# Early norms nine lags apart, the last unit's high bond in a ring slot, one block for the gate pass, low bond issued by GpSimd

## The diff under test

The four early norms start at slot 31 and lie 9 slots apart (before: 39 and 6), have two sets of buffers, and each uses one PSUM bank for both of its intermediate results, in turn banks 1 and 0. ScalarE's square comes four slots after the centring instead of one. The high bond logits of the last unit are read at slot 60 into a ring slot that is no longer used; before they were read into `wpart` after the slots. The low bond logits of the last unit are issued by GpSimd instead of SyncE. The orders of TensorE, ScalarE and VectorE after the slots are changed, the last maximum is split so that only 8 windows are left after the last combination, and the gate pass of batches 4 to 7 stands at the end of the attention block, where each centring waits for the add that it needs.

```diff
-NEXT = dict(centre=39, square=40, sums=41, guard=46, root=47, diag=49, spread=46, scale=52)
-NEXT_EVERY, EARLY = 6, 4
+NEXT = dict(centre=31, square=35, sums=36, guard=42, root=43, diag=44, spread=45, scale=51)
+NEXT_EVERY, EARLY = 9, 4
...
 class EarlyNorm:
     def centre(self, pe, b):
-        if b:
-            pe.wait_ge(self.guarded, b)
+        if b >= 2:
+            pe.wait_ge(self.scaled, b - 1)
...
 # TensorE, after the slots (i: inputs, r: recur)
             early_norm.spread_out(pe, BU - 1)
+            weigh(before, 0..3)
             gate_pass.inputs(pe, 0, 0)
-            weigh(before, 0..3)
-            pe.wait_ge(early_norm.scaled, BU)
-            i(0,1) r(0,0) r(0,1) project(before, 0), (before, 1) i(1,0) r(1,0) i(1,1) r(1,1)
+            r(0,0) project(before, 0), (before, 1)
+            pe.wait_ge(early_norm.scaled, BU)
+            i(0,1) r(0,1) i(1,0) r(1,0) i(1,1) r(1,1)
             weigh(before, 4..7) i(2,0) r(2,0) i(2,1) r(2,1) project(before, 2), (before, 3)
-            i(3,0) i(3,1) turn(LAST_UNIT, 0..15) r(3,0) r(3,1) turn(LAST_UNIT, 16..31)
+            turn(LAST_UNIT, 0..7) i(3,0) r(3,0) i(3,1) r(3,1) turn(LAST_UNIT, 8..31)
             weigh(LAST_UNIT, 0..7) project(LAST_UNIT, 0..3)
+            gate_pass.open_tensor(pe, lambda n: pe.wait_ge(added, 4 * LAST_UNIT + n))
+            for b in range(EARLY, B):
+                gate_pass.turn_tensor(pe, b)
...
 # ScalarE: T = tanh(LAST_UNIT, k), G = gate_pass.tanh(b, k)
-            T0 T1 G00 G01 T2 G10 T3 G11 T4 G20 T5 G21 T6 T7
+            T0 T1 T2 T3 G00 G01 T4 T5 T6 G10 G11 T7 G20 G21
...
 # VectorE, after the slots
-            stage 14, early scale 2, turn_out 10 11, guard 3, stage 15, turn_out 12..15, diag 3, start_states
-            early scale 3, scale(before 0, 1), products(0,0) (0,1), combine 0 1, add(before 0, 1), products(1,0)
-            combine 2, products(1,1), combine 3, maximum 0 1, scale(before 2, 3), combine 4, products(2,0)
-            combine 5, products(2,1), combine 6 7, add(before 2, 3), maximum 2 3, last_shift 0..3
+            stage 14, turn_out 10 11, stage 15, turn_out 12, early scale 2, guard 3, turn_out 13, diag 3
+            turn_out 14 15, start_states, combine 0 1, early scale 3, combine 2 3, scale(before 0, 1)
+            maximum 0, products(0,0) (0,1), maximum 1, combine 4, add(before 0, 1), combine 5 6
+            products(1,0) (1,1), last_low_maximum 0 1, scale(before 2, 3), combine 7, last_maxima
+            last_shift 0, add(before 2), last_shift 1, add(before 3), last_shift 2 3, products(2,0) (2,1)
...
+# GpSimd, after the slots
+            for k in range(2):
+                pool.wait_ge(written[k], 16 * LQ * NQ // 2 * UNITS)
+            pool.wait_ge(turned, 16 * LAST_UNIT)
+            for b in range(BU):
+                src = logit_dram[LAST_UNIT, 2 * HU * b:2 * HU * b + HU, :, 0:W // 2, :]
+                pool.dma_start(wpart[32 * b:32 * b + 32, 0:W // 2, :],
+                               src.rearrange("h c w i -> (h c) w i")).then_inc(last_bond_back, 16)
...
 # SyncE
+                    if now == LAST_UNIT and s == BOND_HIGH:    # 60
+                        quads_written(LAST_UNIT, NQ // 2)
+                        sp.wait_ge(reduced, free_lag + 1)
+                        read_bond(LAST_UNIT, 0)
...
-            softmax(LAST_UNIT, READ_BOND[0])
             softmax(LAST_UNIT, READ_LOW)
-            softmax(LAST_UNIT, READ_BOND[1])
...
-def first_gates(m, gate_pass): ...
```

More of the change, by code:

```diff
@@ L66 @@
 VALUES_OUT = [s + 4 for s in VALUES]
-LATE_PACK, PREPARE = 30, 42
-NEXT = dict(centre=39, square=40, sums=41, guard=46, root=47, diag=49, spread=46, scale=52)
-NEXT_EVERY, EARLY = 6, 4
+LATE_PACK, PREPARE, BOND_HIGH = 30, 42, 60
+NEXT = dict(centre=31, square=35, sums=36, guard=42, root=43, diag=44, spread=45, scale=51)
+NEXT_EVERY, EARLY = 9, 4
 BY_SCALAR = range(1, 16, 2)
@@ L259, in program @@
         ff = FeedForwardBuffers(common)
-        early_norm_buffers = {"square": [attn[:, 0, :]], "diagonal": [scratch(T, "beside_late_pack")],
-                              "small": [scratch(8, "beside_late_pack")]}
+        early_norm_buffers = {"square": [attn[:, 0, :], attn[:, 0, :]],
+                              "diagonal": [scratch(T, "beside_late_pack"), attn[:, 1, :]],
+                              "small": [scratch(8, "beside_late_pack") for _ in range(2)]}
         early_norm = EarlyNorm(dict(common, buffers=early_norm_buffers), "early_norm",
-                               lambda b: psum[:, 0, :], lambda b: psum[:, 1, :], 1)
+                               lambda b: psum[:, 1 - b % 2, :])
         gate_pass = GatePass(common, ff, "ffn1", ff.state, EARLY, early_norm, (2, 0))
         attention(nc, sem, dict(locals()))
-        first_gates(common, gate_pass)
         output_norm_and_mix(common, ff)
@@ L345, with __init__ @@
 class EarlyNorm(Norm):
-    def __init__(self, common, tag, x_bank, y_bank, depth):
-        Norm.__init__(self, common, tag, x_bank, y_bank, depth)
+    def __init__(self, common, tag, bank):
+        Norm.__init__(self, common, tag, bank, bank, 2)
         self.moved = common["sem"](tag + "_moved")
     def centre(self, pe, b):
-        if b:
-            pe.wait_ge(self.guarded, b)
+        if b >= 2:
+            pe.wait_ge(self.scaled, b - 1)
         Norm.centre(self, pe, b)
@@ L365, in sums @@
         for k in range(T // 128):
-            mm = pe.matmul(self.x_bank(b)[:, k:k + 1], self.set("square", b)[:, k * 128:(k + 1) * 128],
+            mm = pe.matmul(self.y_bank(b)[:, k:k + 1], self.set("square", b)[:, k * 128:(k + 1) * 128],
                            self.m["col"]("mean_w")[:, 0:1], start=True, stop=True)
         mm.then_inc(self.summed, 1)
[L370 to L378, removed]
     def scale(self, dve, b):
@@ L408, in attention @@
     bond_back = [sem("bond_of_high_windows"), sem("bond_of_low_windows")]
+    last_bond_back = sem("last_bond_of_low_windows")
     x_back = sem("late_x_loaded_again")
@@ L453, in flat @@
         return t3.rearrange("p a b -> p (a b)")
+    free_lag = SLOTS * UNITS - RING
+    last_bond = flat(diff[:, free_lag % RING, :, :]).rearrange("p (w i) -> p w i", i=W)
     def maxima(v):
@@ L611, in produce @@
                             if b == 0:
-                                pe.wait_ge(exped, 2 * u)
+                                pe.wait_ge(combined, PIECES * u)
                                 pe.wait_ge(added, 4 * HG)
+                            if b == 1:
+                                pe.wait_ge(shifted, 4 * u)
                             early_norm.centre(pe, b)
@@ L629, in _ @@
             early_norm.spread_out(pe, BU - 1)
+            for half in range(4):
+                weigh(before, half)
             pe.wait_ge(diff_by_vector, SLOTS * UNITS)
@@ L632, in _ @@
             gate_pass.inputs(pe, 0, 0)
-            for half in range(4):
-                weigh(before, half)
+            gate_pass.recur(pe, 0, 0)
+            project(before, 0)
+            project(before, 1)
             pe.wait_ge(early_norm.scaled, BU)
             gate_pass.inputs(pe, 0, 1)
-            gate_pass.recur(pe, 0, 0)
             gate_pass.recur(pe, 0, 1)
[L639 to L644, removed]
+            for k in range(2):
+                gate_pass.inputs(pe, 1, k)
+                gate_pass.recur(pe, 1, k)
             for half in range(4, 8):
                 weigh(before, half)
[L647 to L650, removed]
+            for k in range(2):
+                gate_pass.inputs(pe, 2, k)
+                gate_pass.recur(pe, 2, k)
             project(before, 2)
             project(before, 3)
-            gate_pass.inputs(pe, 3, 0)
-            gate_pass.inputs(pe, 3, 1)
-            for h in range(16):
+            for h in range(8):
                 turn(LAST_UNIT, h)
-            gate_pass.recur(pe, 3, 0)
-            gate_pass.recur(pe, 3, 1)
-            for h in range(16, 32):
+            for k in range(2):
+                gate_pass.inputs(pe, 3, k)
+                gate_pass.recur(pe, 3, k)
+            for h in range(8, 32):
                 turn(LAST_UNIT, h)
@@ L715, in _ @@
                     act.activation(v, v, ACT.Gelu, bias=posb[:, s:s + 1]).then_inc(gelu_done, 1)
-            tanh(LAST_UNIT, 0)
-            tanh(LAST_UNIT, 1)
+            for k in range(4):
+                tanh(LAST_UNIT, k)
             gate_pass.tanh(act, 0, 0)
             gate_pass.tanh(act, 0, 1)
-            tanh(LAST_UNIT, 2)
+            for k in range(4, 7):
+                tanh(LAST_UNIT, k)
             gate_pass.tanh(act, 1, 0)
-            tanh(LAST_UNIT, 3)
             gate_pass.tanh(act, 1, 1)
-            tanh(LAST_UNIT, 4)
+            tanh(LAST_UNIT, 7)
             gate_pass.tanh(act, 2, 0)
-            tanh(LAST_UNIT, 5)
             gate_pass.tanh(act, 2, 1)
-            tanh(LAST_UNIT, 6)
-            tanh(LAST_UNIT, 7)
             for n in range(4):
@@ L737, in _ @@
                 last_turn_out(g)
```

(90 more changed lines are left out.)

## The program it belongs to

```python
x = x + attn_a(layernorm(x)); x = x + ffn(layernorm(x)); x = x + attn_b(layernorm(x)); x = x + ffn(layernorm(x))

# attn_a: 16 heads, 64 lags; per head and query t, lag window w
strain = disp_win - disp[:, :, :, None, :]
fused = strain @ strain_fused_w.T + strain_fused_b        # first half: bond, second half: damage
bond_logits = gelu(bond_feats + pos_feat) @ bond_out_w.T
damage = sigmoid(gelu(damage_feats) @ damage_out_w.T + damage_out_b)
weights = softmax(where(cmask, bond_logits - damage * 10.0, -inf))
out = einsum('bhtw,bhtwd->bhtd', weights, val_win) @ c_proj_w.T

# ffn: the state c runs over the first axis (8 batches b), each step (512, 128)
ft = sigmoid(xt @ wf.T + c @ uf.T + bf); it = sigmoid(xt @ wi.T + c @ ui.T + bi)
gt = tanh(xt @ wc.T + c @ uc.T + bc);    c = ft * c + it * gt
h = tanh(x @ wo.T + c_final @ uo.T + bo)
```

## The kernel as it stood

| | before |
|---|---|
| median of 3 runs | 1480.9 us (1479.92 to 1483.24) |
| profiled execution, own time | 1487.15 us |
| its span | 1485.3 us |
| busy PE, DVE, ACT, POOL | 1113.9, 1224.1, 1152.8, 1153.5 us |
| slots of attention | up to 1124 us of the span |
| attention block after the slots | 1124 to 1203 us |
| first_gates | 1203 to 1239 us |

### One profiled run, no edit

How to read it: one execution, slowest core, us unless ns; L and a number is a source line. 1 busy time by engine, 2 the same in 40 slices (tenths; PEclk the granted TensorE clock), 3 DMA queues, 4 the chain that set the end, 5 groups by cost and what they waited for, 6 DMA issues and landing times. The chain is left out here.

```text
span 1485.3 us, 20966 instructions
## 1 busy us (share of the span) xinstructions
PE 1113.9 (75%) x7974; PEld 458.5 (31%) x7974; DVE 1224.1 (82%) x1377; ACT 1152.8 (78%) x875; POOL 1153.5 (78%) x606
## 2 busy tenths in 40 slices
PE   6677766787698669759866975987589788665598
PEld 3223200233133223213321321332136664232285
DVE  6666879898898989899898989989985833899644
ACT  2678899999999999999999999999864423533143
POOL 6899999899999999999999999999880002565210
PEclk8799998899899989989998999999889899876699
DMA  2233451143235114413511442162134000000001
GB/s 82 36 62 62 92 121 45 37 110 73 48 65 122 45 36 97 90 45 86 136 46 29 98 91 50 37 153 66 26 65 101 16 9 0 1 0 0 1 1 57
DMA packets 191604, 86.76 MB, mean 58 GB/s; under 512 B 177552, under 2 KB 178576, under 8 KB 188688
## 3 DMA queue, kind: packets, MB, share of 16 engines
q1 hardware_dynamic: 191504, 85.42, 25.9%
HBM read 45.26 MB, written 40.11 MB: 57 GB/s over the span
## 5 line engine op out<-in xcount | busy, mean ns | idle before, releaser
L951 POOL TENSOR_TENSOR diff<-table 128x976 f32<-128x976 f32 (+15 forms) x512 | 1033.6, 2069 | 53.0 <-PE psum L587 42.5
L715 ACT ACTIVATE diff<-diff,posb 128x1952 f32<-128x1952 f32 (+15 forms) x512 | 934.2, 1905 | 16.5 <-DVE diff L859 14.2
L587 PE MATMUL psum<-diff,outw 128*32 128x512 f32 (+15 forms) x4096 | 561.5, 624 | 194.5 <-ACT diff L715 194.1
L859 DVE TENSOR_TENSOR diff<-table,psum 128x976 f32<-128x976 f32 (+15 forms) x512 | 578.2, 1152 | 43.8 <-PE psum L587 43.6
L587 PEld LDWEIGHTS psum<-diff,outw 128*32 128x32 f32 x4096 | 84.5, 112 | 385.9 <-ACT diff L715 359.1
L504 PEld LDWEIGHTS psum<-weights,band 128*128 128x128 f32 x512 | 98.1, 237 | 196.1 <-issue 141.8
L320 POOL TENSOR_TENSOR diff<-diff,weights 128x4 f32<-128x4 f32 x24 | 29.3, 1223 | 164.3 <-DVE diff L315 164.3
L504 PE MATMUL psum<-weights,band 128*128 128x128 f32 x512 | 134.2, 358 | 30.1 <-DVE side L807 20.1
L746 DVE COPY stage<-psum 128x512 f32<-128x512 f32 x128 | 88.0, 687 | 25.3 <-PE psum L587 25.2
L807 DVE COPY side<-psum 128x512 f32<-128x512 f32 x112 | 76.2, 682 | 17.0 <-PE psum L504 17.0
L337 ACT COPY diff<-psum 128x512 f32<-128x512 f32 x24 | 14.1, 586 | 87.3 <-PE psum L332 87.3
(11 more groups left out here) (136 smaller groups left out, 1220.1 us busy)
## 6 DMA issues: line engine op xcount, KB each, us to landing
logit_scratch<-stage SPq DMA_DIRECT2D x512, 64.0 KB, 2.0
band<-logit_scratch SPq DMA_DIRECT2D x64, 256.0 KB, 5.1
table<-logit_scratch SPq DMA_DIRECT2D x32, 192.0 KB, 3.9
value_scratch<-side SPq DMA_DIRECT2D x64, 64.0 KB, 2.0
residual<-logit_scratch SPq DMA_DIRECT2D x16, 256.0 KB, 4.7
value<-value_scratch SPq DMA_DIRECT2D x8, 512.0 KB, 3.9
xn<-logit_scratch SPq DMA_DIRECT2D x16, 256.0 KB, 4.4
residual<-xT SPq DMA_DIRECT2D x2, 1024.0 KB, 7.9
```

Of the source, the lines that this page charges most:

```text
L587: mm = pe.matmul(logit_ps[32 * b:32 * b + 32, q % 2, t0:], outw[:, d, :], diff[:, (SLOTS * u + s) % RING, b, t0:], start=False, stop=(d == ...
L715: act.activation(v, v, ACT.Gelu, bias=posb[:, s:s + 1]).then_inc(gelu_done, 1)
L859: dve.tensor_tensor(diff[:, n % RING, 0:nb, t0:], table[:, u % 2, 0:nb, PAD + t0 - s:TP - s], own_ps[u % 2][:, :, t0:], ALU.subtract).then ...
L951: pool.tensor_tensor(diff[:, n % RING, nb:, t0:], table[:, u % 2, nb:, PAD + t0 - s:TP - s], table[:, u % 2, nb:, PAD + t0:], ALU.subtract ...
```

## On the chip

The edit saved 0.88% of the run time.

| | before | changed |
|---|---|---|
| median | 1480.82 us (4 runs, 1479.92 to 1483.24) | 1467.88 us (4 runs, 1467.21 to 1469.55) |
| ratio, 95% interval | | 0.9912 (0.9895 to 0.9929) |
| profiled execution, own time | 1487.15 us | 1467.68 us |
| its span | 1485.3 us | 1465.9 us |

A forecast was written before the change was run, and what follows sets the result against it. The prediction took VectorE to be full in the last of eight units, with ScalarE waiting on each early norm. It took 9 + 6 + 2 = 17 us off 1480.9, giving 1464 us, range 1456 to 1474.

The forecast's parts named there:

- The slots give 9 us, since VectorE's own work stays: Last unit's slots: ScalarE's waits for centring go, VectorE's own work stays, so the lags end 9 us earlier.
- The combinations fill idle time, 6 us up to the maximum: After the last gelu: early high bond and combinations first in VectorE's order fill idle time, 6 us off, not 10.
- Nothing is paid behind the maximum: Maximum to last turn-out: the forecast sum of 9, 6 and 2 us holds no term for this stretch.
- The joined block gives 2 us: Last adds to next square: in one block the centring of batch four follows the first add, about 2 us off.
- The low bond by GpSimd may hold up the fourth combination and end at 1485 us: After the slots: late low bond holds VectorE over 20 us, about 1485 us; slower by over 0.2% had chance 0.07.

## Review

### Why the prediction was right in its direction and range, and which step failed

The forecast was 1464 us in a range of 1456 to 1474, as a sum of 9 us in the slots, 6 us up to the maximum and 2 us at the block boundary, 17 us in all. The kernel went from 1480.8 to 1467.9 us, 12.9 us. The main cause is the schedule of the early norms: ScalarE's squares no longer wait 3.0 to 5.4 us each for a centring that TensorE issues one slot ahead. The stretch of slots, from ScalarE's table load for the exponentials of unit 6 to the end of the last gelu, falls from 73.0 to 59.8 us, and with that schedule put alone into the kernel before it falls to 59.7 us.

- *The slots give 9 us, since VectorE's own work stays.* The mechanism was right, the size too small: 13.2 us came. VectorE's last difference ended 64.1 us after the start of the stretch before and 57.9 us after, 6.1 us less, and ScalarE's last gelu ended 1.9 instead of 9.0 us behind it, 7.1 us less. The forecast named waits of VectorE of 5.4 us and a shorter lag of 6 to 7 us, and then put less than their sum. 0.4 us of the 13.2 are paid back ahead of this stretch, where the first of the four norms now lies, so 12.8 us are left. That the distance between centring and square matters was borne out in both directions, counted over all four norms: at four slots instead of one, six apart, 9.9 us fell away (100.7 to 90.7 us); at one slot instead of four, nine apart, 7.8 us came back (87.8 to 95.7 us). The rest, 2.9 us with four slots and 5.0 us with one, came with the spacing of nine, which the forecast did not price, together with its earlier start and second set of buffers.
- *The combinations fill idle time, 6 us up to the maximum.* 6.5 us were measured. The early load of the high bond is what pays: read after the slots instead, with all orders as changed, the first combination waited 6.11 us for its data and the stretch was 41.1 us, as long as before. That holds with the new order; the forecast had the first combination behind the high bond load in the kernel before too, where it waited for no load: by an estimate from issue and median landing the data had been there for some 6 us, and VectorE's order held it. The split of the last maximum (1.04 us behind the last combination instead of 3.63) is in the gain as well and was not tried by itself. And part of that gain is work moved behind the maximum: two adds (1.3 us) and both halves of gate step 2 (2.3 us) now stand there.
- *Nothing is paid behind the maximum.* This is the step that failed. The sum had no term for the stretch from the maximum to the last turn-out, which grew from 24.4 to 31.7 us and took back 7.3 us. 3.5 us are the adds and gate step 2 on VectorE, by the trace: the first turn-out starts 8.2 us after the maximum and not 4.8. 4.2 us are the fourth gate step (number 3), which the new TensorE order puts whole between the first eight turns and the rest, where VectorE has nothing else to do: it waited 6.88 us. With its inputs ahead of the turns and its recurrent part after half of them the stretch was 27.5 us. The step stood in the hole for 6.9 us, some 1.7 of them because its first half ran at a granted clock of 0.60 (4.66 us for what then took 2.92 at 1.00). The forecast looked at TensorE's order only up to the first turn, though the diff shows the move.
- *The joined block gives 2 us.* 1.8 us were measured: with the block put back, the first square came 1.45 us after the last add, joined it came 0.31 us before its end.
- *The low bond by GpSimd may hold up the fourth combination and end at 1485 us.* It did not: the loads had landed some 6 us before that combination ran, which had no wait. That the GpSimd issue is worth anything by itself was not tried.

From before the first norm to the first square of batch 4 the stretches give 13.9 us and the medians 12.9; the 1.0 us between them is within what one execution differs from the next. So the total came out near because two errors of opposite sign met: 4 us too little in the slots, 7 us too much in leaving out the turns. Behind the split of gate step 3 the whole time stayed at 1467.4 us, so that the 4.2 us can be had in the whole kernel is not shown.

Where the norms alone were changed, 6.5 us were lost behind the slots (47.5 instead of 41.0 us up to the maximum), as VectorE's scaling of batch 2 stood in front of the turn-outs and waited 7.92 us for TensorE. About 3.7 of them, an estimate, are TensorE's clock: what it had to finish there took 8.5 us at a granted clock of 0.50 and 4.8 us at 1.00 in the changed kernel. With four slots of distance but six apart the same old order cost nothing (41.1 us): the scaling had no wait, and the clock was 1.00. So the old order can cost what the spacing of nine gives, but how much of that loss the new order itself prevents is not shown. The whole times do not show the loss: with the norms alone the ratio to the kernel before was 0.9922, with all changes 0.9912, within each other's intervals.

### What to carry to other kernels

When an engine in the middle of a ring (here ScalarE) takes a side job, let the producer of its operand run several slots ahead (here that alone was worth 9.9 us), and space the side jobs out (nine slots instead of six, with a ring of six, an earlier start and a second set of buffers, were worth 2.9 to 5.0 us). When steps are moved ahead of a milestone, follow them past it: price the stretch behind the milestone too, on each in-order engine, as one engine's filler put between two short dependent steps becomes the others' wait. After a stage gets shorter, look again at which fixed order now asks for something that is not ready.

### What the runs showed of the hardware

- The same VectorE operation on 128x512 elements with two inputs in SBUF (the diagonal of a norm) took 4.41 us at 1101.66, while GpSimd ran two differences of 3.92 us from 1101.60 on, and 0.69 us at 1115.58, when GpSimd had just finished. The Trainium skill, page GPSIMD Engine Reference, says in its table of properties that GpSimd's SBUF interfaces are shared with VectorE, with contention for VectorE instructions with two SBUF inputs; the trace agrees. But that GpSimd is busy does not settle the time: in the kernel before the operation took 0.80 us at 1095.12, in the midst of four GpSimd differences (1091.39, 8.26 us), and 4.47 us at 1079.09. So this norm step costs between 0.7 and 4.5 us by where it falls.
- Six matmuls of 128x256 in fp32 took 1.46 us at 1158.48 and 2.77 us at 1154.20, four microseconds earlier, after TensorE had stood idle for 2.63 and 3.05 us with a run of 1.98 us between; the granted clock was 0.50, the level of 1.2 GHz, from 1150.0 to 1154.2, then 0.60 to 1158.5 and 1.00, the level of 2.4 GHz, from there to 1162.0. So filler work put into a gap can itself run slower. The Trainium skill, page TensorE: Matmul & The Clock Gate, Part 1, puts it as "the default state is throttled, and activity releases the throttle"; the trace agrees with that.
- The granted clock of one and the same stage differs from trace to trace: over the first 17 us of the mixing block it was 0.90 in the changed kernel, 0.80 in the kernel before and 0.67 with the fourth gate step split, where VectorE's first wait was 2.9 us longer than in the changed kernel. That an edit 47 us ahead brings this about is not shown; a gain of 4 us read from one stage still needs the whole time beside it.
